# Graph layers with routed experts: scatter rows with their expert and weight, and add scaled results into the residual with accumulating scatters

## The diff under test

A scattered row now carries, beside its destination, its two experts and its two weights (`WIDE` is 261 instead of 257), so both choices send the same row. The weights are computed trip by trip in the routed projection, with the exponential of their gap on ScalarE. The residual is stored to DRAM (`K.XD`) in the routed projections, and in the first of them a second sum (`K.XE`) is set to zero. In the experts stage VectorE picks the weight of each row by its expert, ScalarE multiplies the result by it on the way out of PSUM, VectorE adds the bias times the weight, and GpSimd adds the row into the residual by an indirect DMA with `compute_op=add`: in e0 the two halves of a tile go to `K.XD` and `K.XE`, in e1 both go to `K.XD`, one after the other. GpSimd waits for the scatters of the tile before at each tile. The high part of the turned rows is formed by VectorE instead of ScalarE. Stage b0 reloads `K.X`, loads `K.XE` and adds them in one operation a trip; finish copies `K.XD` to the output within DRAM. Where an expert begins, GpSimd splits the last weights before it loads the next first weights. The seven trips of b0 are written out instead of looped on VectorE and on the queue of SyncE.

```diff
-WIDE = DIM + 1
+TO, WHICH, SHARE = DIM, DIM + 1, DIM + 3
+WIDE = DIM + 5
...
-        K.YS = dram("expert_out", [YDUMP + (max(E0, E1) + 1) * MT, DIM])
+        K.XD = dram("residual", [NODEROWS + 2 * MT, DIM])
+        K.XE = dram("second_sum", [NODEROWS + 2 * MT, DIM])
...
         def load_results(sp, i):
-            freed(sp, rows_used, i * BODY)
-            for k in range(2):
-                a = i * (BODY * P) + k * NODEROWS
-                at = slice(a, a + BODY * P) if isinstance(i, int) else bass.ds(sp.snap(a), BODY * P)
-                sp.dma_start(rows[:, k, :, :], K.YS[at, :].rearrange("(t p) d -> p t d", p=P)).then_inc(rows_in, 16)
+            b = i % 2
+            if i >= 2:
+                freed(sp, rows_used, i - 1)
+            at = slice(i * BODY * P, (i + 1) * BODY * P)
+            for to, sums in ((K.X[:, i * BODY:(i + 1) * BODY, :], K.XD), (second[:, b * BODY:(b + 1) * BODY, :], K.XE)):
+                sp.dma_start(to, sums[at, :].rearrange("(t p) d -> p t d", p=P)).then_inc(rows_in[b], 16)
...
+                    sp.wait_ge(consts, 5 if router else 4)
+                    n_st = 32 if router else 16
+                    with sp.Fori(0, TRIPS) as i:
+                        r0 = sp.snap(i * (BODY * P))
+                        freed(sp, y_kept, i * BODY + BODY)
+                        sp.sem_inc(passed, 1)
+                        sp.dma_start(K.XD[bass.ds(r0, BODY * P), :].rearrange("(t p) c -> p t c", p=P),
+                                     K.X[:, bass.ds(i * BODY, BODY), :]).then_inc(stored, 16)
+                        if router:
+                            sp.dma_start(K.XE[bass.ds(r0, BODY * P), :].rearrange("(t p) c -> p t c", p=P),
+                                         zeros[:, :].rearrange("p (o d) -> p o d", o=1).to_broadcast([P, BODY, DIM])).then_inc(stored, 16)
+                        sp.wait_ge(stored, sp.snap(i * n_st + n_st))
+                        sp.sem_inc(passed, 1)
...
-                    if k == 1:
-                        gp.wait_ge(moved, i + 1)
                     for t in range(i * BODY, (i + 1) * BODY):
                         gp.indirect_dma_start(K.XS, bass.IndirectOffsetOnAxis(ap=K.POS[:, t, k:k + 1], axis=0),
                                               Y[:, t, :], None).then_inc(sent[k], 16)
...
-                for i in range(TRIPS + late + 1):
+                for i in range(TRIPS + late):
                     if pre == "attn0" and i < TRIPS:
                         gather(i)
-                    if routed and 0 <= i - late < TRIPS:
+                    if routed and i >= late:
                         scatter(i - late, 0)
-                    if routed and 0 <= i - late - 1 < TRIPS:
-                        scatter(i - late - 1, 1)
+                        scatter(i - late, 1)
                 if routed:
...
-                    if pre == "combine":
-                        v.wait_ge(rows_in, i * 32 + 32)
-                        for j in range(BODY):
-                            Xt = K.X[:, tiles(t0 + j, 1), :].rearrange("p o d -> p (o d)")
-                            Wt = K.WT[:, tiles(t0 + j, 1), :].rearrange("p o d -> p (o d)")
-                            ch.mark(nc.vector.scalar_tensor_tensor(Xt, rows[:, 0, j, :], Wt[:, 0:1], Xt, ALU.mult, ALU.add))
-                        ch.settle()
-                        for j in range(BODY):
-                            Xt = K.X[:, tiles(t0 + j, 1), :].rearrange("p o d -> p (o d)")
-                            Wt = K.WT[:, tiles(t0 + j, 1), :].rearrange("p o d -> p (o d)")
-                            nc.vector.scalar_tensor_tensor(Xt, rows[:, 1, j, :], Wt[:, 1:2], Xt,
-                                                           ALU.mult, ALU.add).then_inc(rows_used, 1)
-                        freed(v, rows_used, i * BODY + BODY)
-                        v.sem_inc(passed, 1)
+                    if pre == "reload":
+                        v.wait_ge(rows_in[i % 2], i // 2 * 32 + 32)
+                        b = i % 2 * BODY
+                        Xt = K.X[:, t0:t0 + BODY, :]
+                        V = nc.vector
+                        V.tensor_tensor(Xt, Xt, second[:, b:b + BODY, :], ALU.add).then_inc(rows_used, 1)
+                        freed(v, rows_used, i + 1)
...
+                        ch.mark(V.tensor_scalar(Y[:, tiles(t0, BODY), WHICH + k:WHICH + k + 1], r[:, :, :], -1.0, float(E), ALU.mult, ALU.add))
...
+                    V.tensor_tensor(gap[:, :, :], top[:, :, 1:2], top[:, :, 0:1], ALU.subtract).then_inc(gap_in, 1)
...
+                    v.wait_ge(gap_out, i + 1)
+                    ch.link(V.tensor_scalar(share[:, :, :], gap[:, :, :], 1.0, None, ALU.add))
+                    ch.link(V.reciprocal(share[:, :, :], share[:, :, :]))
+                    ch.mark(V.tensor_copy(Y[:, tiles(t0, BODY), SHARE:SHARE + 1], share[:, :, :]))
+                    ch.mark(V.tensor_tensor(Y[:, tiles(t0, BODY), SHARE + 1:SHARE + 2], gap[:, :, :], share[:, :, :], ALU.mult))
+                    ch.settle()
                     assert ch.n == placing, ch.n
-                    if not isinstance(i, int) or i > 0:
-                        move(i - 1, t0 - BODY)
                     V.tensor_copy(K.POS[:, tiles(t0, BODY), :], pos[:, :, :]).then_inc(slots_ready, 1)
-                def move(i, t0):
-                    v.wait_ge(sent[0], i * (16 * BODY) + 16 * BODY)
-                    nc.vector.tensor_scalar(Y[:, tiles(t0, BODY), DIM:DIM + 1].rearrange("p t o -> p (t o)"), token[:, tiles(t0, BODY)],
-                                            float(NODEROWS), None, ALU.add).then_inc(moved, 1)
...
+                def shares(n):
+                    act.wait_ge(gap_in, n)
+                    nc.scalar.activation(gap[:, :, :], gap[:, :, :], ACT.Exp).then_inc(gap_out, 1)
...
+                        if routed and j == BODY - 3:
+                            with act.If(i > 0):
+                                shares(i)
...
+                def landed(n):
+                    for s in range(SUB):
+                        gp.wait_ge(sent[s], n * 16)
+                    gp.sem_inc(passed, 1)
+                def scatter(t, b):
+                    for s in range(SUB):
+                        freed(gp, o_ready, t * SUB + (s + 1))
+                        if not deep and s > 0:
+                            gp.wait_ge(sent[s - 1], t * 16 + 16)
+                        gp.sem_inc(passed, 1)
+                        gp.indirect_dma_start(sums[s], bass.IndirectOffsetOnAxis(ap=to[b][:, s:s + 1], axis=0),
+                                              ob[b][:, s, :], None, compute_op=ALU.add).then_inc(sent[s], 16)
...
+                def trip(i, b):
+                    t = i * 2 + b
+                    freed(gp, tile_done, t + 1)
+                    gp.sem_inc(passed, 1)
+                    with begins(gp, t + 1):
+                        e = expert(gp, t + 1)
+                        split_last(e)
+                        next_last(e)
+                        if deep:
+                            next_middle(e)
+                        else:
+                            next_first(e)
+                    if deep:
+                        with begins(gp, t + 2):
+                            next_first(expert(gp, t + 2))
+                    if b == 0:
+                        with gp.If(i > 0):
+                            landed(t)
+                            gp.sem_inc(ob_free, 1)
+                    else:
+                        landed(t)
+                        gp.sem_inc(ob_free, 1)
+                    scatter(t, b)
...
-                with gp.Fori(0, gp.snap(last_pair(gp) + 1)) as i:
-                    for b in range(2):
-                        t = i * 2 + b
-                        freed(gp, tile_done, t + 1)
-                        gp.sem_inc(passed, 1)
-                        if deep:
-                            with begins(gp, t + 2):
-                                next_first(expert(gp, t + 2))
-                        with begins(gp, t + 1):
-                            e = expert(gp, t + 1)
-                            if deep:
-                                next_middle(e)
-                            else:
-                                next_first(e)
-                            split_last(e)
-                            next_last(e)
-                        for s in range(SUB):
-                            freed(gp, o_ready, t * SUB + (s + 1))
-                            gp.sem_inc(passed, 1)
-                            gp.indirect_dma_start(K.YS, bass.IndirectOffsetOnAxis(ap=to[b][:, s:s + 1], axis=0),
-                                                  ob[b][:, s, :], None).then_inc(sent[b], 16)
-                        if b == 1:
-                            for c in range(2):
-                                gp.wait_ge(sent[c], i * (16 * SUB) + 16 * SUB)
-                                gp.sem_inc(ob_free[c], 1)
+                last = last_pair(gp)
```

(146 more changed lines are left out.)

123 lines of the change are left out of this document (56 added, 67 removed).

## What the kernel has to compute

```python
x = x + gnn0(layernorm(x), edges)            # softmax over 4 heads, rows gathered by dst
x = x + ffn0(layernorm(x))                   # 6 experts, 3 layers: 256 -> 256 -> 256 -> 256, relu
x = x + gat1(layernorm(x), edges)            # GAT over edges and self loops, relu
x = x + ffn1(layernorm(x))                   # 8 experts, 2 layers: 256 -> 1024 -> 256, exact gelu

# ffn0: p = softmax(router(x)); top_w, top_i = top_k(p, 2); w = softmax(top_w)
# ffn1: g = x @ Wg + bg;        top_w, top_i = top_k(g, 2); w = softmax(top_w)
out = sum over the two chosen e of  w[e] * (mlp_e(x) + last_bias[e])
```

## The kernel as it stood

| | |
|---|---|
| median of three | 2876.15 us |
| profiled execution | 2872.61 us |
| span | 2871.0 us |
| busy PE / VectorE / ScalarE / GpSimd | 71% / 54% / 33% / 50% |
| DMA | 293.06 MB, 102 GB/s in the mean |

### Its profile

One profiled execution on the slowest core, in us unless ns is written; L12 is line 12 of the kernel. 1 busy time (PEld: TensorE's weight loads), 2 busy tenths in 40 slices (PEclk: granted clock), 3 DMA queues, 4 the chain that ended last, 5 costly groups with the idle time before them and its releaser, 6 DMA issues. The chain is left out here.

```text
span 2871.0 us, 54757 instructions
## 1 busy us (share of the span) xinstructions
PE 2050.3 (71%) x13130; PEld 1845.0 (64%) x13131; DVE 1556.7 (54%) x4111; ACT 936.8 (33%) x2579; POOL 1425.8 (50%) x1463
## 2 busy tenths in 40 slices
PE   2623228898475888877788788786529999999990
PEld 2423217898354666666666666665519999999980
DVE  5366525565473565555555555656624545555445
ACT  1333316675241111111111111112315555555540
POOL 1257753434104777777777777773751222332230
PEclk9855559999686888888888888886559999999995
DMA  6312233333353444444444444443251222121117
GB/s 157 101 45 78 76 116 92 110 102 95 111 172 86 112 112 115 112 113 114 112 115 112 111 115 113 111 115 86 104 142 45 71 73 73 59 88 51 62 37 268
DMA packets 234820, 293.06 MB, mean 102 GB/s; under 512 B 101917, under 2 KB 185524, under 8 KB 234540
## 3 DMA queue, kind: packets, MB, share of 16 engines
q0 software_dynamic: 72016, 202.56, 24.2%
q1 hardware_dynamic: 149222, 76.37, 10.4%
q10 hardware_dynamic: 13544, 13.73, 1.4%
HBM read 214.72 MB, written 78.22 MB: 102 GB/s over the span
## 5 line engine op out<-in xcount | busy, mean ns | idle before, releaser
L1553 POOL DMA_INDIRECT at_G<-h_as,at_idx x850 | 807.2, 950 | 269.1 <-issue 266.1
L1704 PE MATMUL at_pAgg<-at_G,at_OH 128*128 128x260 f32 x1700 | 541.3, 484 | 161.0 <-DVE at_ACC L1602 95.7
L1704 PEld LDWEIGHTS at_pAgg<-at_G,at_OH 128*128 128x128 f32 x1700 | 403.7, 245 | 262.5 <-DVE at_G L1584 181.8
L1169 POOL DMA_INDIRECT expert_out<-e_ob,e_to x212 | 221.2, 1044 | 561.1 <-DVE e_ob L1380 396.0
L1304 ACT ACTIVATE e_full<-e_pH,g_bias_hidden 128x256 f32<-128x256 f32 x640 | 317.2, 496 | 356.2 <-PE e_pH L1202 339.0
L1662 ACT ACTIVATE at_OT<-at_pTr 128x384 f32<-128x384 f32 (+1 forms) x300 | 125.7, 470 | 656.7 <-PE at_pTr L1689 656.5
L1364 DVE TENSOR_TENSOR e_hT_low<-e_full,e_hT_high 128x256 fp32r<-128x256 f32 x536 | 263.3, 504 | 129.8 <-ACT e_hT_high L1305 129.8
L1584 DVE TENSOR_TENSOR at_G<-at_G,at_pIds 128x1536 f32<-128x1536 f32 x150 | 249.8, 1666 | 153.3 <-ACT at_pIds L1669 153.3
L1200 PE MATMUL e_pH<-e_xT_high,e_WA_high 128*128 128x256 f32 x1072 | 308.0, 287 | 4.0 <-DVE e_WA_low L1359 3.0
L1201 PE MATMUL e_pH<-e_xT_low,e_WA_high 128*128 128x256 f32 x1072 | 306.0, 285 | 0.0
L1202 PE MATMUL e_pH<-e_xT_high,e_WA_low 128*128 128x256 f32 x1072 | 304.6, 284 | 0.0
(11 more groups left out here) (301 smaller groups left out, 3629.5 us busy)
## 6 DMA issues: line engine op xcount, KB each, us to landing
e_xs<-slot_rows SPq DMA_DIRECT2D x109, 257.0 KB
at_G<-h_as,at_idx POOLq DMA_INDIRECT x850, 2.8
b_rows<-expert_out SPq DMA_DIRECT2D x14, 896.0 KB
f_rows<-expert_out ACTq DMA_DIRECT2D x14, 896.0 KB, 6.9
g_raw_first<-in_L_ffn_W_dram POOLq DMA_DIRECT2D x8, 1024.0 KB, 5.3
g_raw_last<-in_L_ffn_W_dram POOLq DMA_DIRECT2D x8, 1024.0 KB, 6.7
xt_ar<-a_og SPq DMA_DIRECT2D x7, 910.0 KB, 4.5
h_as<-b_og SPq DMA_DIRECT2D x7, 910.0 KB, 4.5
```

What stands on the lines that cost most here:

```text
L1169: gp.indirect_dma_start(K.YS, bass.IndirectOffsetOnAxis(ap=to[b][:, s:s + 1], axis=0), ob[b][:, s, :], None).then_inc(sent[b], 16)
L1553: gp.indirect_dma_start(G[j][:, c, :], None, K.T1, bass.IndirectOffsetOnAxis(ap=idx[j][:, c:c + 1], axis=0)).then_inc(gathered[j], 16)
L1704: last = nc.tensor.matmul(pAgg[:, 0:DIM + 4], OH[j][:, c, :], G[j][:, c, :], start=(j == 0 and c == 0), stop=(j == NJ - 1 and c == CHUNKS[ ...
```

## Measured

Change in run time: +0.68%.

The changed kernel takes 2893.17 us (median of nine, 2889.95 to 2902.84) beside 2875.06 us for the kernel before: the ratio is 1.0068, 95% interval 1.0056 to 1.0080, so it is slower by about 18 us. The profiled execution has a span of 2891.8 us beside 2871.0 us.

A forecast was written before the change was run, and what follows sets the result against it. It expected the loss in the first expert stage, with VectorE at 6.2 to 6.4 us a tile and GpSimd about the same: 2876 + 66 - 21 - 30 - 4 + 8 = 2895 us, range 2835 to 2950.

The forecast's parts named there:

- The forecast of that stage, +66 us: First expert stage: VectorE would need 6.2 to 6.4 us a tile; 53 tiles at +1.25 us are +66 us.
- to about the same: First expert stage: GpSimd, waiting before each tile for the last tile's scatters, would need about VectorE's 6.2 to 6.4 us.
- The wait at each tile: First expert stage: GpSimd waits for the last tile's scatters before each tile, not after each pair (4.68 us idle then).
- VectorE as the rival: First expert stage: VectorE's added work (rounding, picking weights, dearer add) sets the pace, 6.2 to 6.4 us a tile.
- The reload in the projection after it: Projection after the first expert stage: one add of about 2 us and two buffers; trip 14.1 to near 11 us, 21 us less.
- the turning of tiles: Same projection: turning and copying seven tiles holds the trip near 11 us, where add and buffers would give 9 us.
- The last stage: Finish: 67 us become one 6.4 MB copy of 25 to 45 us, at 287 GB/s down to half that; 30 us less.
- The last expert stage: Bound by PE, it keeps its length, with 4 us more at its end for two scatters in turn.
- splitting weights earlier: Splitting the last weights first, where an expert begins, saves PE about 4 us.
- all the rest, for which a cost of 4 us was set: The sum's -4 (split weights) and +8 us: 4 us for scatters in turn, 4 us for residual stores and longer chains.

## Afterwards

### Why the prediction was right in its time and only half right in its cause

- **The main cause of the 18 us.** The change saves 43 us in the last stage and 28 us in the second layer's first projection, and loses 73 us in the first expert stage, 12 us in the last one and 8 us elsewhere. The loss in the first expert stage comes above all from the accumulating scatters. Put alone into the kernel before, they lengthened that stage from 327.0 to 385.1 us and the kernel from 2879.2 to 2936.6 us. With plain scatters put back into the changed kernel, so that the rows are overwritten instead of summed, the stage took 31 us less than its 399.6 us, and with the rounding back on ScalarE as well 60 us less.
- **The forecast of that stage, +66 us, against +72.6 us measured.** The size was near, the reason only half right. The prediction put most of it on VectorE, at 6.2 to 6.4 us a tile instead of 4.9 us: the rounding (0.8 us a tile), the picking of weights (0.9 us) and a dearer add. (By these figures the sum is 68 to 78 us for the stage's 52 tiles, not 66 us.) It had GpSimd come "to about the same" through a wait at each tile. The step that failed is this one: it priced the accumulating scatter like the plain one. Its preparation takes 1.54 us instead of 0.96 us, and it lands 3.8 us after its issue instead of 2.6 us. So a tile's chain on GpSimd is 1.54 us and 0.30 us up to the second scatter, 3.8 us to its landing and 1.0 us that the profile does not name: 6.63 us in the steady tiles near 570 us, and 7.7 us for ten tiles in which the landing took up to 4.6 us. By the same sum plain scatters would need about 4.9 us (an estimate: 0.96 + 0.30 + 2.6 + 1.0). That the chain came out next to the 6.2 to 6.4 us of VectorE is luck. The wait at each tile, which the prediction blamed, made the kernel before faster when it was put in alone (2856.1 us, the stage 15 us shorter).
- **VectorE as the rival.** The rounding alone, moved to VectorE in the kernel before, cost 3.6 us in the stage (the kernel 1.0010 times as long, interval 1.0000 to 1.0019). Moved back to ScalarE in the changed kernel it did not help: the stage took 18 us more, and the kernel 1.0120 times as long as the kernel before instead of 1.0068 times. GpSimd's chain took 7.4 to 7.7 us a tile in that run, its second scatter landing after 4.4 us, and VectorE, ScalarE and PE waited for it in turn; what lengthened the landing stays open. But VectorE was a close second, as forecast: with plain scatters a tile took 6.4 us, set by VectorE, and moving the rounding away as well shortened the stage from 368.5 to 339.6 us. Even so VectorE's work would have made it 41 us longer and not 66 us, since PE's wait for the last weights, 26.2 us in the kernel before, all but went (2.6 us). The costs do not add up: they are chains of nearly equal length, and the longest counts.
- **PE's part of it.** In this stage PE's waits for its operands grew from 38.5 to 85.0 us. Its granted clock was 0.89 instead of 0.95, and its busy time rose from 269 to 284 us for the same matmuls. What drew the clock down is not shown: with plain scatters PE waited nearly as long, 78.3 us, and had 0.95 and 270 us. The rows of the windows view, before and after (stretch, length, PE busy first, clock and DMA share and GB/s last):

```profile
426.00:740.00 314.00, 268.77 (x2080) 260.51 (x2080) 172.38 (x479) 196.94 (x478) 120.30 (x125) 0.95 0.32 97
```
```profile
432.00:820.00 388.00, 284.39 (x2080) 274.69 (x2080) 235.41 (x640) 213.10 (x530) 187.10 (x126) 0.89 0.47 80
```

- **The reload in the projection after it.** The forecast was 21 us less, through one add of 2 us and a second buffer, with a trip of 11 us; measured are 28 us. The trips took 8.1 to 11.7 us, 10.3 us in the mean against 14.05 us before, which is 22 us; another 5 us lie behind the start of the last add. The later trips were held by the DMA of the rows (2.5 to 3.2 us of waiting each) and not, as forecast, by the turning of tiles.
- **The last stage.** Forecast were 25 to 45 us for a copy within DRAM and 30 us less; it took 23.2 us and saved 43.2 us. The copy of 6.4 MB from DRAM to DRAM landed in 20.8 us, which is 308 GB/s: above the 287 GB/s that was the upper end of the assumed rates. This is the largest term that was mis-sized, and it makes up for the last expert stage.
- **The last expert stage.** The forecast was 4 us more at the end, 4 us less by splitting weights earlier. From the last result of VectorE to the start of the last stage it took 17.0 us instead of 10.1 us, because the two scatters of a tile go one after the other, 4.6 us apart, and the first of them had to wait for the tile before (it was issued 3.2 us after VectorE had the result). The other 5 us lie before that. PE did wait less for the split weights, 3.8 us instead of 7.5 us, and lost it elsewhere. Here the accumulating scatters cost little else: their chain was 9.4 us a tile where GpSimd had fallen behind, and PE's tile is 11.8 us.
- **The sum.** Forecast was +19 us, measured +18 us (+21 us between the profiled executions). Four parts were off. The first expert stage cost 7 us more than forecast, and all the rest, for which a cost of 4 us was set, 15 us more; the reload saved 7 us more and the last stage 13 us more. That they cancel is luck.
- **A wait that can be dropped in part at most.** Two tiles of different experts can hold rows of the same node, so there the scatters of the tile before must have landed. The Trainium skill, page "DMA: Bandwidth & Descriptors", section "Rules for kernel authors", says that an accumulating DMA reads its destination and writes it later with nothing holding the bytes in between, and to wait for the earlier DMA's semaphore. No run here tried it without. Tiles of one expert never share a node, since a node's two experts differ, so by that argument the wait is needed only where the expert changes, five times in the first expert stage; the buffers ask only for the landing of the tile before the last. That kernel was not built, and it is the obvious next one: the wait for landing is 3.24 us of each 6.63 us. The same page of the Trainium skill, section "SWDGE vs HWDGE vs iDMA", says that accumulation is for DMAs issued from GpSimd only, so by that rule the 1.54 us cannot be moved to another queue; no run here shows that either.

- **The first weights at the changes of expert.** PE waits 20.5 to 22.7 us for their low part in every kernel with the new expert stage, with plain scatters too, and 3.0 us in the kernel before. It is not the new order of loads and splits on GpSimd: the weights were loaded and ScalarE had their high part ready 2.2 to 6.0 us before VectorE began the low part (0.0 to 0.9 us in the kernel before). It is VectorE's order: the result, the rounding and the picking of weights stand ahead of it. The changed kernel's third change of expert:

```profile
570.78 0.63 ACT L1334 ACTIVATE e_WA_high<-g_raw_first 128x512 fp32r<-128x512 f32 x1 [0.64 <-issue]
...
574.45 0.22 DVE L1428 SCALAR_TENSOR_TENSOR e_picked<-e_xs,g_iota 128x4 f32<-128x4 f32 x1
...
576.73 0.69 DVE L1415 TENSOR_TENSOR e_WA_low<-g_raw_first,e_WA_high 128x512 fp32r<-128x512 f32 x1 [1.64 <-issue]
```

The picking of weights alone is 2.3 us of this delay (574.45 to 576.73). No run put the low part ahead of it.

What stays open: what lengthened the landing of the scatters in ten tiles of the changed kernel and in the kernel with the rounding back on ScalarE, and what drew PE's clock down.

### What to carry to other kernels

Price an accumulating scatter by itself before it replaces an add elsewhere: here it cost 0.58 us more of GpSimd and 1.2 us more of landing each time, and an engine that must wait for the landing pays both in every round. It is cheap where the tile is long (11.8 us) and dear where it is short (4.9 us), so a design that is right for one stage can be wrong for the other. Where three engines run within 10% of each other, read the longest chain and the next one before moving work between them: having the rounding on VectorE and not on ScalarE cost the stage 4 us in the kernel before and 29 us with plain scatters in the changed one, and saved 18 us with accumulating ones. Look at the changes of expert, too, and not only at the steady tile: there PE waited 26.2 us before, and a wait placed otherwise took 11 us of it away. And count before you believe a releaser: where the profile named VectorE's result, the scatter sent an earlier one.

### What the runs showed of the hardware that was not expected

- An indirect DMA of 128 rows of 1 KB with `compute_op=add` took 1.54 us to prepare and landed after 3.8 us; the plain one took 0.96 us and 2.6 us. In ten tiles of the changed kernel it took 1.7 us and landed after up to 4.6 us. The number of packets on its queue rose from 72016 to 92368 for 203 MB in both kernels, which is 96 more for each of the 212 accumulating scatters.
- A copy from DRAM to DRAM ran at 308 GB/s over 6.4 MB, as fast in bytes moved as loads into and stores from SBUF together had been (287 GB/s).
